# Product peaks read from PSUM by VectorE, four h rows summed by ScalarE, x spread two steps ahead, and a shorter scan in tanh

**Profile.** How to read it: one execution, slowest core, us unless ns; L and a number is a source line. 1 busy time by engine, 2 the same in 40 slices (tenths; PEclk the granted TensorE clock), 3 DMA queues, 4 the chain that set the end, 5 groups by cost and what they waited for, 6 DMA issues and landing times. The chain is left out here.

```text
span 516.5 us, 4578 instructions; the slowest of 8 cores (509.2 to 516.5 us)
## 1 busy us (share of the span) xinstructions
PE 317.0 (61%) x1417; PEld 229.8 (44%) x1417; DVE 453.1 (88%) x630; ACT 388.7 (75%) x771; POOL 106.5 (21%) x90
## 2 busy tenths in 40 slices
PE   0283782855562556874974956850982963489943
PEld 0273771745552543562652643640561641256513
DVE  0989898999995999999899899996896996897996
ACT  0089779887576899968888997983799899883860
POOL 0513114142114132132122131103114111000000
PEclk9997786996875786975986995975895896676966
DMA  8200000000000000000000000000000000000000
GB/s 230 82 1 1 0 1 0 0 1 1 0 2 0 0 1 1 1 0 0 1 1 0 1 0 1 2 0 0 0 1 1 1 1 0 20 1 0 1 0 20
DMA packets 2040, 4.85 MB, mean 9 GB/s; under 512 B 480, under 2 KB 1120, under 8 KB 1888
## 3 DMA queue, kind: packets, MB, share of 16 engines
q1 hardware_dynamic: 2016, 4.56, 3.1%
HBM read 4.30 MB, written 0.26 MB: 9 GB/s over the span
## 5 line engine op out<-in xcount | busy, mean ns | idle before, releaser
L540 ACT ACTIVATE x_links<-x_links 128x383 f32<-128x383 f32 x176 | 89.0, 521 | 12.4 <-POOL x_links L345 12.4
L384 PE MATMUL x_prod<-ones,bias_in 128*128 128x512 f32 x44 | 34.3, 780 | 96.4 <-POOL diag L261 69.2
L345 POOL TENSOR_SCALAR x_links<-x_links 128x1016 f32<-128x1016 f32 x22 | 35.0, 1590 | 202.4 <-DVE x_links L732 112.1
L742 DVE TENSOR_REDUCE h_sums<-h_links 128x8 f32<-128x3064 f32 x22 | 72.4, 3332 | 0.1
L440 PE MATMUL side<-hs_all,wT 128*128 128x512 f32 x96 | 54.1, 678 | 24.0 <-ACT gate L573 14.9
L384 PEld LDWEIGHTS x_prod<-ones,bias_in 128*128 128x128 f32 x44 | 10.9, 249 | 107.3 <-POOL diag L261 73.5
L508 ACT ACTIVATE x_grid_part<-x_prod 128x512 f32<-128x512 f32 x44 | 28.4, 650 | 30.7 <-PE x_prod L388 30.6
L732 DVE TENSOR_TENSOR_SCAN h_links<-keep,h_grid_part 128x1024 f32<-128x1024 f32 x22 | 49.3, 2275 | 1.9 <-ACT h_grid_part L508 1.9
L732 DVE TENSOR_TENSOR_SCAN x_links<-keep,x_grid_part 128x1024 f32<-128x1024 f32 x22 | 50.3, 2285 | 0.0
L508 ACT ACTIVATE h_grid_part<-h_prod 128x512 f32<-128x512 f32 x44 | 26.3, 599 | 23.9 <-PE h_prod L388 21.5
L515 ACT COPY x_links<-x_prod 128x512 f32<-128x512 f32 x44 | 38.0, 871 | 7.9 <-PE x_prod L395 7.1
(11 more groups left out here) (192 smaller groups left out, 979.0 us busy)
## 6 DMA issues: line engine op xcount, KB each, us to landing
hs_all<-in_xT_all SPq DMA_DIRECT2D x1, 2048.0 KB, 11.4
gate<-in_w_ffn SPq DMA_DIRECT2D x1, 576.0 KB, 12.6
gate<-in_x_rep SPq DMA_DIRECT2D x1, 352.0 KB, 3.5
gate<-in_wx_rep SPq DMA_DIRECT2D x1, 256.0 KB, 3.6
gate<-in_wh_rep SPq DMA_DIRECT2D x1, 256.0 KB, 4.8
xT_own<-in_xT_own SPq DMA_DIRECT2D x1, 256.0 KB, 12.8
x_own<-in_x_own SPq DMA_DIRECT2D x1, 256.0 KB, 2.6
out<-x_own SPq DMA_DIRECT2D x2, 128.0 KB, 1.8
```

Source lines behind the costliest of these rows:

```text
L345: nc.gpsimd.tensor_scalar(minus_slots(c)[:, rows, 0:P - 1], prefix_slots(c)[:, rows, 0:P - 1], -1.0, 1.0, ALU.mult, ALU.mult).then_inc(neg ...
L384: nc.tensor.matmul(out, bias_in[:, :], ones[:, :], start=True, stop=False)
L540: nc.scalar.activation(row, row, ACT.Copy, accum_out=sums[X][:, n:n + 1]).then_inc(x_rows_summed, 1)
L742: return v.tensor_reduce(sums[H][:, rows], links[H][:, rows, 0:CHAIN - 1], AX.X, ALU.add)
```

**Timings so far.**

| | before |
|---|---|
| time, median of 3 runs | 518.04 us (516.09 to 518.55) |
| profiled execution, its own time | 518.33 us |
| span of the slowest core, and of all | 516.5 us (509.2 to 516.5) |
| VectorE busy | 453.1 us, 88% |
| ScalarE busy | 388.7 us, 75% |
| TensorE matmuls busy | 317.0 us, 61% |
| GpSimd busy | 106.5 us, 21% |
| VectorE, h rows summed (L742) | 22 x 3332 ns |
| VectorE, prefix sums of h (L732) | 22 x 2275 ns, 1024 elements each |
| VectorE, fma scan of tanh (L794) | 11 x 3092 ns, 1408 elements each |
| ScalarE, magnitudes of tiles (L573) | 48 x 691 ns |
| ScalarE, grid copies of x (L508) | 44 x 650 ns |
| TensorE, first x matmul (L384), idle before it | 96.4 us, of it 69.2 us for GpSimd's diagonal |

**Computes.**

```python
def step(prev_h, xw_t):                      # 32 steps, H = 128, x is (128, 32, 128)
    next_h = jnp.tanh(xw_t + prev_h @ Wh)
hs = scan(step, cond_1024, x @ Wx + b)
t    = act_qdq(hs)                           # 16 bits: scale = max(|hs|) / 32767
up   = act_qdq(t @ lpbq_dequant(w_up).T)     # 128 -> 384
gate = act_qdq(t @ lpbq_dequant(w_gate).T)   # 128 -> 384
sig  = fixed_qdq_u16(sigmoid(gate))
o    = act_qdq(act_qdq(gate * sig) * up)
return x + o @ lpbq_dequant(w_down).T
```

**Patch.** Tiles whose peaks are wanted are made in pairs, and VectorE reduces each pair (1024 elements) with its absolute value straight from PSUM, at six places of the step; ScalarE's magnitudes and the staging buffer go. In steps 4 to 7 ScalarE sums the last four h rows, so VectorE's second reduce takes four rows instead of eight. x gets two diagonals, which GpSimd fills two steps ahead. GpSimd makes no term of tanh any more: VectorE makes seven terms, adds them up in two reduces, and scans three slots an element instead of eight (528 elements instead of 1408). TensorE puts down the bias of three h banks before it waits for the diagonal, and makes the first two x grids ahead of the side work. ScalarE sums four x rows between the h grid copies, and copies two x grids before the other twelve. The tokens of the tiles lose their bias before the spread of step 4 instead of after its prefix sums. Gate tiles are eight a step, and the early sigmoids come after the last step's side work. The diff is cut to its core; what is left out is declarations and names.

```diff
+        def h_rows_on_scalar(t):
+            return 4 if 0 <= t - FIRST_TILE_STEP < TILE_STEPS else 0
+
+        ROWS_BESIDE_GRID = (0, 0, 1, 2, 4)
+        X_ORDER = ((1, HALVES[0]), (0, HALVES[1]), (1, HALVES[1]))
...
+        PAIRS = M * NCH
+        PAIRS_PER_STEP = 6
...
+        BEFORE_GRID, AMID_LOW, AFTER_GRID, AFTER_LOW, AFTER_THAT, AT_END = range(PAIRS_PER_STEP)
...
-            first = (NCH, NCH + SLOTS_PER_STEP - 1, GATES)
-            return [first[step - 1] + n for n in in_slot(slot, first[step] - first[step - 1])]
+            return [NCH * GATE_STEPS.index(t) + n for n in in_slot(slot, NCH)]
...
-        diag = [sb(f"diag{c}", [P, G, OWN, K], F32R) for c in (X, H)]
+        diag = [[sb(f"x_diag{i}", [P, G, OWN, K], F32R) for i in range(2)], [sb("h_diag", [P, G, OWN, K], F32R)]]
...
+        one_sq = factor[:, :, STARTS[0] + 1, 0]
+        correction = addend[:, 1:, 0].rearrange("p (n j) -> p n j", j=NH)
+        guesses = addend[:, 1:, 1]
+        guesses_before = addend[:, 0:OWN * NH, 1]
+        minus_guesses = addend[:, 1:, 2]
+        term = [terms[:, :, j] for j in range(TERMS)]
...
             def x_diagonal(u):
 
-                pool.wait_ge(low_sums[X], G * u)
-                pool.wait_ge(prefix_ready[H], PARTS * u)
-                spread(nc.gpsimd, X, f(x_piece[:, :, u, :]), slice(0, OWN)).then_inc(x_diag_ready, 1)
+                if u > 1:
+                    pool.wait_ge(low_sums[X], G * (u - 1))
+                spread(nc.gpsimd, X, u, f(x_piece[:, :, u, :]), slice(0, OWN)).then_inc(x_diag_ready, 1)
...
-            def tanh_terms(t):
-                pool.wait_ge(sq_split, t + 1)
-                nc.gpsimd.tensor_tensor(sq_low[:, :], sq, f(sq_f32r[:, :]), ALU.subtract).then_inc(sq_low_ready, 1)
-                pool.wait_ge(sq_low_ready, t + 1)
-                pool.wait_ge(v_high_split, t + 1)
-                nc.gpsimd.tensor_tensor(term[2], sq_low[:, :], f(v_split[:, 0, :]), ALU.mult).then_inc(pool_terms, 1)
-                pool.wait_ge(v_low_split, t + 1)
-                nc.gpsimd.tensor_tensor(term[3], sq_low[:, :], f(v_split[:, 1, :]), ALU.mult).then_inc(pool_terms, 1)
...
+            def pair(t, place):
+                q = pair_at(t, place)
+                if q is None:
+                    return
+                if q == 0:
                     pe.wait_ge(w_copied, 3)
                     pe.wait_ge(tokens_ready, TOKEN_PARTS)
-                if n >= SIDE_BANKS:
-
-                    pe.wait_ge(y_copied, n - SIDE_BANKS + 1)
-                nc.tensor.matmul(side[n % SIDE_BANKS][:, :], wT[:, j, m, :], token_chunk(c),
-                                 start=True, stop=True).then_inc(y_ready, 1)
+                else:
+                    pe.wait_ge(y_peaked, q)
+                j, ms, cs = pair_of(q)
+                for bank, m, c in zip(side, ms, cs):
+                    nc.tensor.matmul(bank, wT[:, j, m, :], token_chunk(c), start=True, stop=True).then_inc(y_ready, 1)
...
+                for g in range(G - 1):
+                    grid_bias(h_prod[:, g, :])
                 side_work(t, 0)
+                pair(t, BEFORE_GRID)
                 for g in range(G):
                     pe.wait_ge(h_diag_ready if g < G // 2 else h_late_diag_ready, t + 1)
-                    grid_products(H, h_prod[:, g, :], g)
+                    if g == G - 1:
+                        grid_bias(h_prod[:, g, :])
+                    grid_products(H, h_prod[:, g, :], g, t)
                 side_work(t, GRID_SLOT)
-                for g in range(G):
-                    low_products(H, h_prod[:, g, :], g, t)
+                for half, place in zip(HALVES, (AMID_LOW, None)):
+                    for g in half:
+                        low_products(H, h_prod[:, g, :], g, t)
+                    if place is not None:
+                        pair(t, place)
+                if more_x:
+                    for g in HALVES[0]:
+                        x_grid(t + 1, g)
+                pair(t, AFTER_GRID)
                 slot = GRID_SLOT + 1
                 side_work(t, slot)
-                for half in HALVES:
-                    for part in (x_grid, x_low):
-                        for g in half:
-                            if more_x:
-                                part(t + 1, g)
-                            slot += 1
-                            side_work(t, slot)
+                for part, half in X_ORDER:
+                    for g in half:
+                        slot += 1
+                        side_work(t, slot)
+                        if more_x:
+                            (x_low if part else x_grid)(t + 1, g)
+                    if half is HALVES[0]:
+                        pair(t, AFTER_LOW)
+                        pair(t, AFTER_THAT)
+                for slot in range(slot + 1, SLOTS_PER_STEP):
+                    side_work(t, slot)
+                pair(t, AT_END)
...
+            def fold_h(u):
+
+                rows = h_rows_on_scalar(u)
+                if rows:
+                    act.wait_ge(low_copied[H], G * (u + 1))
+                    act.wait_ge(negated[H], PARTS * (u + 1))
+                for n in range(OWN - rows, OWN):
+                    row = links[H][:, n, 0:CHAIN - 1]
+                    nc.scalar.activation(row, row, ACT.Copy, accum_out=sums[H][:, n:n + 1]).then_inc(h_rows_summed, 1)
...
                     copy_grid(H, h_prod[:, g, :], g, t)
+                    fold_x(t, ROWS_BESIDE_GRID[g], ROWS_BESIDE_GRID[g + 1])
                 side_work(t, GRID_SLOT)
                 for i, half in enumerate(HALVES):
                     for g in half:
                         copy_low(H, h_prod[:, g, :], g, t)
                     negate(H, t, i)
-                fold_x(t, 0, OWN // 2)
-                fold_x(t, OWN // 2, OWN)
+                fold_h(t)
+                if more_x:
+                    for g in HALVES[0]:
+                        x_grid(t + 1, g)
+                fold_x(t, ROWS_BESIDE_GRID[-1], OWN // 2)
                 slot = GRID_SLOT + 1
                 side_work(t, slot)
-                for i, half in enumerate(HALVES):
-                    for part in (x_grid, x_low):
-                        for g in half:
-                            if more_x:
-                                part(t + 1, g)
-                            slot += 1
-                            side_work(t, slot)
-                            if t == GATE_STEPS[-1]:
-                                early_sigmoid(slot - GRID_SLOT - 2)
-                    if more_x:
-                        make_x_odd(t + 1, i)
+                fold_x(t, OWN // 2, OWN)
+                for part, half in X_ORDER:
+                    for g in half:
+                        slot += 1
+                        side_work(t, slot)
+                        if more_x:
+                            (x_low if part else x_grid)(t + 1, g)
+                    if more_x and part:
+                        make_x_odd(t + 1, HALVES.index(half))
+                for slot in range(slot + 1, SLOTS_PER_STEP):
+                    side_work(t, slot)
+            for n in range(NCH):
+                early_sigmoid(n)
...
+                pair_peak(t, AFTER_THAT)
                 guess = op(v.tensor_tensor_scan(guesses, sq, flat(coeff[:, :, :]), 0.0, ALU.mult, ALU.add))
-                v.tensor_copy(sq_f32r[:, :], sq).then_inc(sq_split, 1)
+                n_sq_high = op(v.tensor_copy(sq_split[:, 0, :], one_sq))
+                after(n_sq_high)
+                op(v.tensor_tensor(sq_split[:, 1, :], one_sq, f(sq_split[:, 0, :]), ALU.subtract))
                 after(guess)
 
-
-                v.tensor_copy(v_split[:, 0, :], guesses_before).then_inc(v_high_split, 1)
-                n_prod = op(v.tensor_tensor(product[:, :], sq, guesses_before, ALU.mult))
-                op(v.tensor_scalar(term[TERMS - 1], guesses, -1.0, None, ALU.mult))
-                dve.wait_ge(v_high_split, t + 1)
-                v.tensor_tensor(v_split[:, 1, :], guesses_before, f(v_split[:, 0, :]), ALU.subtract) \
-                    .then_inc(v_low_split, 1)
+                n_prod = op(v.scalar_tensor_tensor(out=term[0], in0=sq, scalar=-1.0, in1=guesses_before,
+                                                   op0=ALU.mult, op1=ALU.mult))
+                n_high = op(v.tensor_copy(v_split[:, 0, :], guesses_before))
+                op(v.tensor_scalar(minus_guesses, guesses, -1.0, None, ALU.mult))
                 after(n_prod)
-                n_back = op(v.tensor_tensor(back[:, :], guesses, product[:, :], ALU.subtract))
-                dve.wait_ge(sq_split, t + 1)
-                op(v.tensor_tensor(high_high[:, :], f(sq_f32r[:, :]), f(v_split[:, 0, :]), ALU.mult))
+                n_back = op(v.tensor_tensor(back[:, :], guesses, term[0], ALU.add))
+                after(n_high)
+                n_low = op(v.tensor_tensor(v_split[:, 1, :], guesses_before, f(v_split[:, 0, :]), ALU.subtract))
                 after(n_back)
```

(116 more changed lines are left out.)

76 lines of the change are left out of this document (27 added, 49 removed).

**Predicted.** Prediction: each exact step bound by VectorE (88% busy), ScalarE's x rows second. Gains 15 + 6 + 2 + 4 less 5 make 22 us, less 5 us allowance: 501 us, 8 times in 10 between 492 and 511.

**After the run.** New time over old: 0.9897, so faster.

The changed kernel takes 512.65 us (median of 4, 510.48 to 514.2) beside 518.29 us for the kernel before on the same chip (median of 4): ratio 0.9897, 95% interval 0.985 to 0.9945. It is 1.0% faster, where 501 us had been forecast.

The account below looks back on a forecast made before the run.

Parts of the forecast that it names:

- the tile steps: Steps 4 to 7: ScalarE's longer chain hides the h rows' saving; only the quarters' wait gives about 1 us each.
- Steps 0 to 2: Steps 0 and 1, among those waiting for ScalarE: x rows between grid copies, two early copies, early bias gain about 1 us each.
- 4 us from the quarters: Steps 4 to 7: a shorter wait for TensorE's quarters gains about 1 us a step, 4 in the sum.
- peaks inside tanh and waits of the pairs: Allowance of 5 us taken off the gain, for peaks inside tanh and new waits on a single pair of banks.
- Tanh: All 11 steps: shorter scan, all terms on VectorE; saves about 1.4 us a step, 15 us in all.
- Steps 8 and 3: Both wait for ScalarE: about 1 us gain each; step 8 also loses 6.7 us of VectorE reduces, 2 counted.
- Steps 9 and 10: Among the steps that wait for ScalarE: about 1 us a step from moved x rows, early grid copies and bias.
- The tokens ahead of the spread: Step 4: 7.25 us of tokens move ahead of the spread, onto ScalarE's chain; 5 us lost.

**Why the prediction was wrong.**

The direction was right; the gain was forecast as 17 us (501 us, 492 to 511) and came out at 5.6 us (518.29 to 512.65 us), outside the range. **The main cause is that the change gives back about 22 us in three places of its new order and division of work**, of which the prediction saw only the tile steps, and those too kindly. With those three undone and all the rest kept, the kernel takes 490.06 us. That the miss is not larger is luck: two gains were underestimated, and made up for part of what was lost.

- **Steps 0 to 2, counted as a gain.** The prediction said that four x rows between the grid copies and two x grid copies ahead of the others bring about 1 us a step, in steps 0 and 1 too. The x grids ahead of the rows cost far more: in step 0 GpSimd's first x diagonal is not ready and TensorE waits for it until 47.8 us. It does so in the old order too, but now ScalarE stands 3.83 us before the grid's copy, with twelve rows behind it in its program, and VectorE waits 6.35 us for x rows where it is 1.41 us in the old order. The three steps take 111.3 us against 107.6 us before, though tanh is 6 us shorter in them. With the old order in these three steps alone the kernel takes 502.63 us, 10 us less than changed. I had checked when the x rows end, but not whether what now stands ahead of them would be ready. In step 1 the loss is carried on: VectorE waits 3.09 us for TensorE's quarters (the split state that TensorE lays out for the next diagonal) and 1.98 us for x rows, where with the old order it waits 0.81 us in all, and the step takes 31.7 us instead of 36.1. That TensorE's x banks and plain states of the step before make the quarters late there is read from their order in the program; no run moved them alone.
- **The early sigmoids, not priced at all.** They moved behind the gate tiles of the last exact step, and two gate tiles more were put into it. ScalarE's run of tiles and sigmoids went from 14.0 to 19.6 us. The second part of the kernel waits for it, so much of what the last step gained was lost: VectorE waits 9.7 us there instead of 2.2. With the sigmoids alone put back between the tiles the run is 15.2 us, VectorE waits 5.3 us and the kernel takes 507.24 us, 5.4 us less.
- **Tile steps, the mechanism right and the size too kind.** The prediction held that ScalarE's chain hides what VectorE saves by four h rows, and still counted a net gain: 4 us from the quarters and 5.6 us of tanh, less 5 us for the tokens. The 5 us that it took off for peaks inside tanh and waits of the pairs bring that to about nothing. The steps took 5.9 us more instead. VectorE waits 20.6 us in all for pairs of tiles, which is new. Giving the four h rows back to VectorE alone brings about 4 us (508.96 us); together with the other two edits it brings that wait down to 4.5 us, where the other two alone leave it at 18.7 and 18.6 us. So it is ScalarE's load, with the h rows ahead of the x grid copies that TensorE's pair has to wait for, and not the passing of one pair of banks, that makes most of it. The peak inside tanh takes 1.2 us and a wait of up to 0.9 us a step, about what the shorter tanh saves (11.6 to 12.0 us against 11.9 before).
- **Tanh, the term mis-sized and its worth misread.** 1.4 us a step was forecast and 2.0 us measured (11.9 to 9.9 us). I took all of it to the end. On the kernel before, tanh alone is worth 5 us (513.36 us), as 16.8 of the 22 us turn into a longer wait for TensorE's quarters (9.8 to 26.6 us): the next step's x work runs under tanh and then ends behind it. In the changed kernel the same tanh is worth 17.8 us (530.43 us with the old one put back). That the x diagonals and x grids come earlier there is the likely reason; no run shows it by itself. So neither part has a price of its own: each is worth about 13 us more with the other. It also means that tanh alone brings the kernel before to where the whole change brought it (513.36 and 512.65 us), and that all the rest without the tanh makes it 2.4% slower.
- **Steps 8 and 3, the unseen gain.** I counted about 4 us of gain in step 8: 2 us for the reduces that leave, and what every such step wins. It fell from 44.6 to 34.3 us. Before, GpSimd's all-reduce of the peaks stood ahead of its second negation of the x links, and ScalarE stood 8.57 us before its x rows for it. In the changed kernel the peaks are known before the spread and the all-reduce comes early. Step 3 has an all-reduce too, for which ScalarE stood 3.86 us before; now it comes behind the negation, and the step fell from 40.4 to 36.3 us. ScalarE's wait for GpSimd is 0.2 us in all, 12.4 us before. This is read from the two traces; no run moved the all-reduce alone. With the new tanh alone the all-reduce kept its place, ScalarE still stood 8.81 us in step 8, and the step still took 44.8 us. Steps 9 and 10 gained 8.2 us together (70.1 to 61.9 us), where the prediction's terms give about 5.
- **The tokens ahead of the spread** were priced at the 7.25 us of the old trace. They took 3.82 us, as GpSimd's diagonal is no longer made beside them. Step 4 still took 3.1 us longer than before, more than half of what the tile steps lost.

**What to carry to other kernels.**

When work is reordered on an engine that runs in program order, ask of each moved instruction whether its input is there by then, first of all in the first pass of a loop, where no lead has been built up. Here a wait of TensorE's that had cost nothing became costly when ScalarE's ready work was put behind it. What an engine saves on a loop's chain counts only as far as the work that runs beside it ends in time; so price the shorter chain and the earlier side work together. And work at the end of a block is on the path of whatever waits for the block, even when the chain of the loop is not.

**What the runs showed of the hardware.**

A VectorE instruction can be held for as long as a GpSimd one beside it lasts. Before, the four token instructions of step 4, of one shape, took 667 ns at the least and 4114 ns at the most, while GpSimd made a diagonal in 4.09 us (192.72 us on); in the changed kernel, with only a negation of 1.90 us on GpSimd beside them, the longest took 2043 ns and all four 3.82 us. By the Trainium skill, "SBUF — State Buffer", section "SBUF: two separate sides", the pair of ports that VectorE and GpSimd share is an exclusive lock, taken for the whole instruction, and not a bandwidth split. The trace agrees: the held instruction of 4114 ns ends at 197.36 us, 0.55 us after GpSimd's diagonal.

GpSimd's all-reduce shows as 0.37 us in step 8 of the kernel before, but GpSimd's next instruction starts 7.3 us after its start (349.65 to 356.91 us), with no wait of the profile's in between. In the three other places of the two traces it is 8.4, 7.5 and 8.0 us. Whatever stands behind it on GpSimd must be able to spare that; timelines of GpSimd and, last, of ScalarE in that step:

```profile
349.65 0.37 POOL L360 PARTITION_ALL_REDUCE peak_all<-peak  x1 [15.09 <-DVE peak L925]
356.91 1.53 POOL L345 TENSOR_SCALAR x_links<-x_links 128x1016 f32<-128x1016 f32 x1 [6.88 <-issue]
...
358.54 0.52 ACT L540 ACTIVATE x_links<-x_links 128x383 f32<-128x383 f32 x1 [8.57 <-POOL x_links L345]
```

TensorE's clock had a small part in the late pairs. In step 6 of the changed kernel TensorE stood 2.80 us for ScalarE's grid copies. The twelve low matmuls that follow ran at a granted clock of 0.50, the lower of the two levels (1.2 GHz), most of them 0.42 us each; those of the second half of the banks ran at 1.00 (2.4 GHz), 0.28 us each (us from:to, length, busy of the engines, PEclk, DMA share, GB/s):

```profile
276.00:278.80 2.80, 2.75 (x13) 2.75 (x14) 1.25 (x1) 2.80 (x10) 0.00 (x0) 0.50 0.00 0
287.00:288.60 1.60, 1.60 (x13) 1.52 (x13) 1.56 (x8) 1.14 (x3) 0.00 (x0) 1.00 0.00 0
```

Behind the slow low matmuls TensorE made the pair for which VectorE waits 5.18 us, still at 0.50:

```profile
278.78 3.62 PE L438 MATMUL side<-hs_all,wT 128*128 128x512 f32 x4
```

These four matmuls took 1.06 us each. In step 5, behind a wait of 3.22 us for the grid copies, three of the four took 0.59 us, and VectorE waited 4.09 us for that pair. So most of the pairs' wait stands there without the lower clock. Why the clock fell at that moment is not shown.
